# The short unit group of the first layer moved to the front, its spare gate columns holding the router's weights

## The chip, the cores and the metric

The kernel runs on the eight cores of one Trainium2 chip, one batch element a core, with no traffic between cores. The metric is the device time of the slowest core in microseconds (us). The engines of a core are named as in the profile: PE (TensorE matmuls), PEld (TensorE's weight loads), DVE (VectorE), ACT (ScalarE), POOL (GpSimd) and SP (the queue that issues most transfers).

## The reference, cut to what matters

Each core has 128 tokens of 256 features. There are four residual steps: a cross attention, a mixture of experts, a second cross attention, a second mixture of experts. The change touches the first mixture only.

```python
h = _layernorm(x)                                  # (128 tokens, 256)
logits = h @ router_w.T                            # 16 experts
probs = softmax(logits); top 4, normalised to 1 -> comb
g = einsum('nh,ehi->eni', h, w_gate)               # 16 experts of 176 units
u = einsum('nh,ehi->eni', h, w_up)
y = einsum('eni,eih->enh', silu(g) * u, w_down)
routed = einsum('enh,ne->nh', y, comb)
shared = silu(h @ sh_gate) * (h @ sh_up) @ sh_down # 704 units
sg = sigmoid(h @ sh_gate_w)                        # one column
x = x + routed + sg * shared
```

## The kernel before, in words

The 16 x 176 units of the experts and the 704 of the shared part are laid side by side as 3520 units, and cut into groups of `UNITS` = 512: groups 0 to 5 are full and group 6, the last of the layer, has 448. The second layer's 32 x 96 units make groups 7 to 12, all full. Each group has a block of gate weights, one of up weights and one of down weights in HBM.

The products with the gate and up weights are made in fp32r from operands that are split in a high and a low part: high x high, high x low, low x high, each for two halves (k) of the 256 features, so six matmuls for a group's gate (L929) and six for its up weights. ACT makes the high parts of the weights (L403), DVE and POOL the low ones (L313), several groups ahead; the splits of groups 0 to 2 are made during the attention. The tokens' transposed features get their high part from ACT (L472) and their low part from DVE (L637).

What follows for each group j: ACT takes silu of the gate product (`silu(j)`, L487), DVE multiplies by the token's weight of the expert and by the up product, one instruction for each stretch of units with one expert (`gated(j)`, L678), PE transposes the result in four pieces (`turn_units(j)`, L939), ACT copies it out (`units_out(j)`, L493), and PE multiplies with the down weights (`down(j)`, L950), adding over all groups in one PSUM bank.

The order on PE is written out by hand in `experts`: gate of group 0, the router's matmuls (`route`, L910 to L912: three products for each half of the features), up of 0, all of group 1, gate of 2, `turn_units(0)`, up of 2, `turn_units(1)`, `down(0)`, then for each further group its gate and up, the transposes of the group before last and a `down`. Engines wait for each other by counting semaphores: `f_g` counts finished gate products, `f_silu`, `f_u`, `f_gated`, `f_turned`, `f_copied` and `f_down` the others. DVE's `router` waits for the semaphore `r0_logits`, that the last router matmul raises, and makes the weights `comb` from the logits: maximum (L649), shift and scale by the token's 1/deviation (L650, L652), then ACT's Exp (L477, L480), then a chain of small instructions (L654 to L669). ACT loads a table of functions by hand ahead of each change of function: for Exp at L508, after it has taken the root for the 1/deviation (`root`, L408), and for Silu at L510. `gated(0)` needs `comb`, silu and the up product.

SP issues the loads of the weights in the order of the groups. The slot of group j + 6 is that of group j, so its load waits for `f_g` or `f_u` of group j.

The weights of both routers are two stretches of the tensor `late` (36 and 64 columns), split into `r_hi` (L621) and `r_lo` (L622) by DVE.

Of the kernel before, what the change touches and what calls it, by code (L numbers as in the profile page):

```python
# [13 lines left out]
ALU = mybir.AluOpType  # L14
ACT = mybir.ActivationFunctionType
AX = mybir.AxisListType.X
# [7 lines left out]
D = 256  # L24
KT = D // P
# [10 lines left out]
E0, K0, I0, SH = 16, 4, 176, 704  # L36
E1, K1, I1 = 32, 8, 96
UNITS = 512
CHUNKS = UNITS // P
FLAT0, FLAT1 = E0 * I0 + SH, E1 * I1  # L40
G0, G1 = -(-FLAT0 // UNITS), FLAT1 // UNITS
# [6 lines left out]
RING, DOWN_RING = 6, 6  # L48
# [8 lines left out]
N_PROJ = AT_MASK + KT  # L57
AT_IDENT, AT_WV, AT_BV, AT_R0 = 0, P, 2 * P, 3 * P
R0_COLS = E0 + 2
AT_R1 = AT_R0 + KT * R0_COLS  # L60
N_LATE = AT_R1 + KT * E1


FILLS = [(kind, c) for c in range(QUADS) for kind in "kq"]
# [20 lines left out]
LOW_BY = lambda j, p: "P" if j < EARLY_GROUPS or p == PIECES - 1 else "V"  # L85


def units_of(j):
    return min(UNITS, FLAT0 - j * UNITS) if j < G0 else UNITS


def segments(j):

    found, n = [], units_of(j)
    at = 0
    while at < n:
        u = (j if j < G0 else j - G0) * UNITS + at
        if j < G0:
            e = min(u // I0, E0)
            end = (e + 1) * I0 if e < E0 else FLAT0  # L100
        else:
            e = u // I1
            end = (e + 1) * I1
        upto = min(n, at + end - u)
        found.append((at, upto, e))
        at = upto
    return found
# [24 lines left out]
def program(nc, a, out):  # L132
    with ExitStack() as ctx:
# [3 lines left out]
        def sem(name):  # L137
# [46 lines left out]
        hT_hi = sb("hT_hi", [P, KT, P], F32R)  # L184
        hT_lo = sb("hT_lo", [P, KT, P], F32R)
        rout = sb("rout", [P, 6, E1 + 8])
        rcol = sb("rcol", [P, 8])
# [9 lines left out]
        wv, bv = late[:, AT_WV:AT_WV + P], late[:, AT_BV:AT_BV + P]  # L197
        routers = late[:, AT_R0:N_LATE]
        r_hi, r_lo = sb("r_hi", [P, N_LATE - AT_R0], F32R), sb("r_lo", [P, N_LATE - AT_R0], F32R)
        rT = [[part[:, at:end].rearrange("p (k e) -> p k e", k=KT) for part in (r_hi, r_lo)]  # L200
              for at, end in ((0, AT_R1 - AT_R0), (AT_R1 - AT_R0, N_LATE - AT_R0))]
        comb = rout[:, 5, :]

        ps = [ctx.enter_context(nc.psum_tensor(f"ps{i}", [P, UNITS], F32)) for i in range(8)]
# [1 line left out]
        ps_half = (ps[1][:, 0:D], ps[3][:, 0:D])  # L206
        ps_read = ps[0][:, 0:KT * (HEADS + P)].rearrange("p (t n) -> p t n", t=KT)
        ps_o = ps[3][:, 0:D]
        ps_turn, ps_logits = ps[2][:, 0:D], ps[2][:, D:D + E1]
        ps_acc = ps[3][:, 0:D]  # L210

        LD = {n: sem("ld_" + n) for n in ("x", "mem", "proj", "sel", "late", "mask_row", "mask_u8", "gather")}
# [12 lines left out]
        R = [{n: sem(f"r{i}_{n}") for n in names} for i in range(2)]  # L225
# [4 lines left out]
        F = {n: sem("f_" + n) for n in names}  # L230
# [300 lines left out]
        def _(dve):  # L531
            link = Chain(dve, dve_chain)
# [107 lines left out]
            def router(layer, f):  # L640

                r = rstd[:, 2 * layer + 1:2 * layer + 2]
                e, top = (E0, E1)[layer], (K0, K1)[layer]
                pad = 8 - top
                sh, ex, pr, left, cu, cb = (rout[:, j, 0:e + pad] for j in range(6))
                if pad:
                    link.aside(dve.memset(pr[:, e:e + pad], -1.0))
                dve.wait_ge(f["logits"], 1)
                link(dve.tensor_reduce(rcol[:, 0:1], ps_logits[:, 0:e], AX, ALU.max, negate=True))  # L649
                dve.tensor_scalar(sh[:, 0:e], ps_logits[:, 0:e], rcol[:, 0:1], r, ALU.add, ALU.mult).then_inc(f["shift"], 1)  # L650
                if layer == 0:
                    dve.tensor_scalar(rcol[:, 3:4], ps_logits[:, E0:E0 + 1], r, None, ALU.mult).then_inc(f["sg_in"], 1)  # L652
                dve.wait_ge(f["expd"], 1)
                link(dve.reciprocal(rcol[:, 1:2], rcol[:, 1:2]))  # L654
                link(dve.tensor_scalar(pr[:, 0:e], ex[:, 0:e], rcol[:, 1:2], None, ALU.mult))
                link(dve.max(top8[:, :], pr[:, 0:e]))
                if pad:
                    link(dve.memset(top8[:, top:8], -1.0))
                link(dve.match_replace(left, top8[:, :], pr, 0.0))
                link(dve.scalar_tensor_tensor(cu[:, 0:e], pr[:, 0:e], 1.0, left[:, 0:e], ALU.mult, ALU.subtract,  # L660
                                              accum_out=rcol[:, 2:3]))
                link(dve.tensor_scalar(rcol[:, 2:3], rcol[:, 2:3], 1e-9, None, ALU.max))
                link(dve.reciprocal(rcol[:, 2:3], rcol[:, 2:3]))
                if layer == 0:
                    dve.wait_ge(f["expd"], 2)
                    link(dve.tensor_scalar(rcol[:, 4:5], rcol[:, 4:5], 1.0, None, ALU.add))
                    link(dve.reciprocal(rcol[:, 4:5], rcol[:, 4:5]))
                    link.aside(dve.tensor_scalar(comb[:, E0:E0 + 1], rcol[:, 4:5], r, None, ALU.mult))
                link(dve.tensor_scalar(cb[:, 0:e], cu[:, 0:e], rcol[:, 2:3], r, ALU.mult, ALU.mult))  # L669
# [62 lines left out]
        def _(pe):  # L732
# [113 lines left out]
            for i in range(HEADS + LAG):  # L846
                m = i - LAG
# [48 lines left out]
                    m = pe.transpose(ps_turn[:, k * P:(k + 1) * P], rows[:, k * P:(k + 1) * P], ident)  # L896
                m.then_inc(N[i]["turned"], 1)

            def route(layer, f):
                e = (R0_COLS, E1)[layer]  # L900
                pe.wait_ge(routers_split, 1)
                pe.wait_ge(f["hT_lo"], 1)
                hi, lo = rT[layer]
                for k in range(KT):
                    m = three(ps_logits[:, 0:e], hT_hi[:, k, :], hT_lo[:, k, :], hi[:, k, :], lo[:, k, :], k == 0, k == KT - 1)
                m.then_inc(f["logits"], 1)

            def three(o, hi_l, lo_l, hi_r, lo_r, start, stop):

                pe.matmul(o, hi_l, hi_r, start=start, stop=False)  # L910
                pe.matmul(o, hi_l, lo_r, start=False, stop=False)
                return pe.matmul(o, lo_l, hi_r, start=False, stop=stop)  # L912

            def front(j, blocks=(0, 1), rows=None):

                n, slot = units_of(j), j % RING
                for b, bank, free, done in [((0, 0, "silu", "g"), (1, 4, "gated", "u"))[b] for b in blocks]:
                    if rows:
                        pe.wait_ge(rows["hT_hi"], 1)
                    wait_split(pe, j, HALVES * (b + 1) - 1)  # L920
                    if j >= 2:
                        pe.wait_ge(F[free], j - 1)
                    o = ps[bank + j % 2][:, 0:n]
                    steps = [(rows_part, weights_part, k) for rows_part, weights_part in ((hT_hi, w_hi), (hT_hi, w_lo), (hT_lo, w_hi))
                             for k in range(KT)]
                    for i, (rows_part, weights_part, k) in enumerate(steps):
                        if rows and i == 2 * KT:
                            pe.wait_ge(rows["hT_lo"], 1)
                        m = pe.matmul(o, rows_part[:, k, :], weights_part[:, slot, b, k * UNITS:k * UNITS + n],  # L929
                                      start=(i == 0), stop=(i == len(steps) - 1))  # L930
                    m.then_inc(F[done], 1)
# [21 lines left out]

            def experts(first, last, layer):
                front(first, [0], R[layer])
                route(layer, R[layer])
                front(first, [1])
                front(first + 1)
                front(first + 2, [0])
                turn_units(first)  # L960
                front(first + 2, [1])
                for j in range(first, last + 1):
                    if first < j <= last - 2:
                        front(j + 2)
                    if j < last:
                        turn_units(j + 1)
                    down(j, first, last)
# [4 lines left out]
            for k in range(KT):  # L972
                for s in range(KT):
                    m = pe.matmul(ps_turn[:, k * P:(k + 1) * P], centre[:, int(k != s), :], read_t[:, s, :], start=False,  # L974
                                  stop=(k == s == KT - 1), skip_group_check=True)
            m.then_inc(N[1]["turned"], 1)
            for t in range(KT):
                m = pe.transpose(ps_o[:, t * P:(t + 1) * P], read_t[:, t, :], ident)
# [13 lines left out]
            for k in range(KT):  # L992
                m = pe.matmul(o, hT[:, k, :], memT[:, k, :], start=False, stop=(k == KT - 1))
# [10 lines left out]
            for k in range(KT):  # L1004
                m = pe.matmul(ps_turn[:, k * P:(k + 1) * P], mem_c[:, k * P:(k + 1) * P], attT[:, :], start=False, stop=(k == KT - 1),
                              skip_group_check=True)
# [15 lines left out]
def groups_of(gate, up, down):  # L1022

    n = gate.shape[1]
    groups = -(-n // UNITS)
    fill = groups * UNITS - n
    laid = [np.pad(w, ((0, 0), (0, fill))).reshape(KT, P, groups, UNITS).transpose(2, 1, 0, 3).reshape(groups, P, BLOCK)
            for w in (gate, up)]
    laid.append(np.pad(down, ((0, fill), (0, 0))).reshape(groups, CHUNKS, P, D).transpose(0, 2, 1, 3).reshape(groups, P, BLOCK))
    return np.stack(laid, axis=2)  # L1030
# [72 lines left out]
```

## Time and profile before

| what | value |
|---|---|
| time, median of 3 runs (range) | 116.05 us (116.01 to 116.07) |
| time of the profiled execution | 115.92 us |
| its span, slowest core (core 1) | 113.7 us |
| spans of the eight cores | 113.1 to 113.7 us |
| granted TensorE clock | 0.999 to 1.000 of full speed |
| busy share of PE, DVE, ACT, POOL | 93%, 67%, 64%, 36% |

The time of an execution is its slowest core's span and 2.2 us around it (115.92 and 113.7). All times within the execution are microseconds from the start of the span. PE records overlap, since matmuls are pipelined: the distance between the starts of successive ones tells what one costs, not the duration of one.

### The profile page before, as it was taken

What the parts mean: (1) busy time and instruction counts of PE and PEld (TensorE: products, weight loads), DVE (VectorE), ACT (ScalarE), POOL (GpSimd) and SP (SyncE); (2) the same over time, 40 slices, a digit from 0 to 9 for tenths busy, and PEclk for the clock granted to TensorE, in tenths of its full rate; (3) what the DMA queues carried; (4) which work ended last, traced back from release to release, by engine and by line L of the source; (5) the groups of instructions that cost most, each with busy time, mean ns of one, the idle gap of its engine ahead of it and who ended that gap; (6) DMA issues with size and microseconds to landing.
All of it is one profiled execution on the core that took longest, in us unless ns stands there. A gap on an engine that the chain in (4) does not pass through costs nothing.

```text
span 113.7 us, 1806 instructions; the slowest of 8 cores (113.1 to 113.7 us)
## 1 busy us (share of the span) xinstructions
PE 105.9 (93%) x570; PEld 78.3 (69%) x570; DVE 76.3 (67%) x197; ACT 72.5 (64%) x130; POOL 41.1 (36%) x55
## 2 busy tenths in 40 slices
PE   5889999999997899999999999997899999999990
PEld 2334486556653688888888898734687888888870
DVE  0666999465998458999948658673669998240401
ACT  4246947497876189899584954977499997222300
POOL 7981089994524000412422404130000899000000
PEclk9999999999999999999999999999999999999999
DMA  3899999999992027206999999999970000000001
GB/s 87 129 306 288 352 322 366 340 326 359 344 353 75 0 68 206 98 0 187 233 269 310 298 330 326 317 310 324 342 267 6 0 0 0 0 0 0 0 0 46
DMA packets 6784, 21.56 MB, mean 190 GB/s; under 512 B 884, under 2 KB 1784, under 8 KB 6776
## 3 DMA queue, kind: packets, MB, share of 16 engines
q1 hardware_dynamic: 6632, 21.32, 60.1%
q10 hardware_dynamic: 144, 0.13, 0.4%
q8 instruction: 4, 0.07, 0.2%
q14 instruction: 4, 0.03, 0.1%
HBM read 21.32 MB, written 0.13 MB: 189 GB/s over the span
## 4 chain that ended last, share of the span: by engine, by line
PE 84%; DMA 4%; ACT 4%; DVE 3%; issue 1%; SPq 1%; DVEq 0%
PE ps L929 32%; PE ps L950 20%; PE ps L736 5%; PE ps L939 5%; PE ps L787 4%; DMA sel_in<-in_sel 4%; PE ps L776 4%; PE ps L817 4%; PE ps L753 2%; PE ps L801 2%; ACT L522 1%; PE ps L827 1%; PE ps L974 1%; PE ps L798 1%; DVE x L691 1%
## 5 line engine op out<-in xcount | busy, mean ns | idle before, releaser
L313 POOL TENSOR_TENSOR w_lo<-raw,w_hi 128x512 fp32r<-128x512 f32 x19 | 29.1, 1543 | 48.9 <-ACT w_hi L403 46.5
L403 ACT ACTIVATE w_hi<-raw 128x512 fp32r<-128x512 f32 x48 | 27.4, 626 | 0.0
L313 DVE TENSOR_TENSOR w_lo<-raw,w_hi 128x512 fp32r<-128x512 f32 x33 | 26.3, 846 | 1.5 <-ACT w_hi L403 1.4
L950 PE MATMUL ps<-w_down,unitT 128*128 128x256 f32 (+1 forms) x104 | 24.5, 380 | 0.0
L678 DVE SCALAR_TENSOR_TENSOR arena<-arena,rout,ps 128x96 f32<-128x96 f32 (+12 forms) x59 | 15.2, 324 | 11.0 <-ACT arena L487 10.3
L950 PEld LDWEIGHTS ps<-w_down,unitT 128*128 128x128 f32 (+1 forms) x104 | 18.8, 190 | 2.4 <-issue 0.3
L929 PE MATMUL ps<-w_hi,hT_hi 128*128 128x512 f32 (+1 forms) x52 | 18.0, 427 | 0.6 <-ACT hT_hi L472 0.6
L929 PE MATMUL ps<-w_hi,hT_lo 128*128 128x512 f32 (+1 forms) x52 | 16.2, 393 | 0.0
L929 PE MATMUL ps<-w_lo,hT_hi 128*128 128x512 f32 (+1 forms) x52 | 16.2, 392 | 0.0
L736 PE MATMUL ps<-zeros 128*128 128x512 bf16 x42 | 13.7, 423 | 1.5 <-DVE zeros L580 1.2
L487 ACT ACTIVATE arena<-ps,rstd 128x512 f32<-128x512 f32 (+1 forms) x13 | 8.8, 685 | 9.7 <-PE ps L929 9.7
L565 DVE TENSOR_REDUCE neg_max<-ps 128x2 f32<-128x512 f32 x16 | 10.8, 690 | 4.8 <-PE ps L776 4.8
L493 ACT ACTIVATE unitT<-ps 128x512 f32<-128x512 f32 x13 | 7.8, 598 | 6.6 <-PE ps L939 6.2
L435 ACT ACTIVATE arena<-ps 128x512 f32<-128x512 f32 x16 | 9.2, 596 | 4.1 <-PE ps L787 3.9
L929 PEld LDWEIGHTS ps<-w_hi,hT_lo 128*128 128x128 f32 x52 | 9.8, 188 | 2.2
L929 PEld LDWEIGHTS ps<-w_lo,hT_hi 128*128 128x128 f32 x52 | 9.7, 187 | 2.2
L929 PEld LDWEIGHTS ps<-w_hi,hT_hi 128*128 128x128 f32 x52 | 9.3, 189 | 2.7 <-ACT hT_hi L472 1.2
L736 PEld LDWEIGHTS ps<-zeros 128*128 128x128 bf16 x42 | 3.6, 107 | 6.7 <-issue 4.6
L776 PE MATMUL ps<-k_bd,q_st 128*128 128x512 f32 x16 | 7.9, 492 | 0.2
L939 PE MATMUL ps<-late,arena 128*128 128x128 f32 (+1 forms) x52 | 7.8, 272 | 0.0
L939 PEld LDWEIGHTS ps<-late,arena 128*128 128x128 f32 (+1 forms) x52 | 6.4, 140 | 1.7
L787 PE MATMUL ps<-q_st,k_bd 128*128 128x256 f32 x32 | 7.1, 309 | 0.3 <-ACT q_st L425 0.2
(152 smaller groups left out, 113.6 us busy)
## 6 DMA issues: line engine op xcount, KB each, us to landing
raw<-in_weights SPq DMA_DIRECT2D x26, 512.0 KB, 9.1
w_down<-in_weights SPq DMA_DIRECT2D x13, 512.0 KB, 9.2
late<-in_late SPq DMA_DIRECT2D x1, 242.0 KB, 4.0
gather<-in_gather SPq DMA_DIRECT2D x1, 144.0 KB, 11.3
proj<-in_proj ACTq DMA_DIRECT2D x1, 131.0 KB, 3.0
x<-in_x SPq DMA_DIRECT2D x1, 128.0 KB, 2.8
mem<-in_mem SPq DMA_DIRECT2D x1, 128.0 KB, 2.7
out_x<-x SPq DMA_DIRECT2D x1, 128.0 KB, 1.9
```

What stands on the lines that cost most here:

```text
L313: eng.tensor_tensor(piece("lo", j, p), piece("raw", j, p), piece("hi", j, p).bitcast(F32), ALU.subtract).then_inc(lo_done[who], 1)
L403: high = Splitter(act, "A", lambda o, i: act.activation(o, i, ACT.Copy))
L435: act.activation(prob[:, i % PROBS, :], ps_exp(i)[:, :], ACT.Exp, scale=float(HD) ** -0.5).then_inc(A["exp"], 1)
L487: act.activation(gate[:, j % 2, 0:n], ps[j % 2][:, 0:n], ACT.Silu, scale=rstd[:, layer:layer + 1]).then_inc(F["silu"], 1)
L565: dve.tensor_reduce(neg_max[:, c % 2, t, :].rearrange("p (g n) -> p g n", g=PER)[:, pair * PAIR:(pair + 1) * PAIR, ROW_MAX], ps[4 + i % 2] ...
L678: ins = dve.scalar_tensor_tensor(unit[:, j % 2, at:end], gate[:, j % 2, at:end], comb[:, e:e + 1], ps[4 + j % 2][:, at:end], ALU.mult, ALU ...
L736: pe.matmul(ps[bank][:, :], zeros[:, 0:P], zeros[:, :], start=True, stop=True)
L776: pe.matmul(ps[4 + i % 2][:, :], q_st[:, c, t * P:(t + 1) * P], k_bd[:, c, pair * PAIR:(pair + 1) * PAIR, :], start=True, stop=True).then_ ...
L787: m = pe.matmul(ps_exp(i)[:, g * D:(g + 1) * D], k_bd[:, c, pair * PAIR + g, s * P:(s + 1) * P], q2_st[:, c % 2, :], start=True, stop=True)
L929: m = pe.matmul(o, rows_part[:, k, :], weights_part[:, slot, b, k * UNITS:k * UNITS + n], start=(i == 0), stop=(i == len(steps) - 1))
L939: m = pe.transpose(ps[6 + j % 2][0:n, c * P:(c + 1) * P], unit[:, j % 2, c * P:c * P + n], ident)
L950: m = pe.matmul(ps_acc, unitT[0:n, j % 2, u], w_down[0:n, j % DOWN_RING, w], start=(j == first and c == 0), stop=(j == last and c == chunk ...
```

## The change

The 3520 units are cut the other way round: group 0 has 448 (`SHORT`), groups 1 to 6 have 512. The 64 spare columns of group 0 lie between unit 447 and unit 448 of the weights in HBM; in the gate block the first 18 of them hold the 16 columns of the router, the one column of the shared part's gate, and one of zeros. Group 0's gate matmuls are 466 columns wide, so the logits come out in the same PSUM bank as its gate product (`ps[0]`, columns 448 to 465). The six separate matmuls of `route` for layer 0 are gone, and DVE waits for `f_g` in place of `r0_logits`. The first router's weights leave `late`, which falls from 484 to 448 columns, and so `r_hi` and `r_lo` from 100 to 64. The second layer keeps its router matmuls.

```diff
-AT_R1 = AT_R0 + KT * R0_COLS
-N_LATE = AT_R1 + KT * E1
+N_LATE = AT_R0 + KT * E1
...
+SHORT = FLAT0 - (G0 - 1) * UNITS
+
+
 def units_of(j):
-    return min(UNITS, FLAT0 - j * UNITS) if j < G0 else UNITS
+    return UNITS if j else SHORT
+
+
+def first_unit(j):
+    return (j - G0) * UNITS if j >= G0 else max(0, SHORT + (j - 1) * UNITS)
...
-        u = (j if j < G0 else j - G0) * UNITS + at
+        u = first_unit(j) + at
...
-        ps_turn, ps_logits = ps[2][:, 0:D], ps[2][:, D:D + E1]
+        ps_turn, ps_logits = ps[2][:, 0:D], (ps[0][:, SHORT:SHORT + R0_COLS], ps[2][:, D:D + E1])
...
-                dve.wait_ge(f["logits"], 1)
-                link(dve.tensor_reduce(rcol[:, 0:1], ps_logits[:, 0:e], AX, ALU.max, negate=True))
-                dve.tensor_scalar(sh[:, 0:e], ps_logits[:, 0:e], rcol[:, 0:1], r, ALU.add, ALU.mult).then_inc(f["shift"], 1)
+                logits = ps_logits[layer]
+                if layer:
+                    dve.wait_ge(f["logits"], 1)
+                else:
+                    dve.wait_ge(F["g"], 1)
+                link(dve.tensor_reduce(rcol[:, 0:1], logits[:, 0:e], AX, ALU.max, negate=True))
+                dve.tensor_scalar(sh[:, 0:e], logits[:, 0:e], rcol[:, 0:1], r, ALU.add, ALU.mult).then_inc(f["shift"], 1)
...
-                n, slot = units_of(j), j % RING
+                slot = j % RING
                 for b, bank, free, done in [((0, 0, "silu", "g"), (1, 4, "gated", "u"))[b] for b in blocks]:
+                    n = units_of(j) + (R0_COLS if j == b == 0 else 0)
...
             def experts(first, last, layer):
                 front(first, [0], R[layer])
-                route(layer, R[layer])
+                if layer:
+                    route(R[layer])
...
+    def spread(w, axis, between):
+
+        first, rest = np.split(w, [SHORT], axis)
+        pads = [(0, 0), (0, 0)]
+        pads[axis] = (0, UNITS - SHORT - between.shape[axis])
+        return np.concatenate([first, np.pad(between, pads), rest], axis)
```

On PE, at the start of the first layer's experts (the gate of group 0, the router, the up of group 0; `w_hi` and `w_lo` are the weights' parts, `hT_hi` and `hT_lo` the tokens', `r_hi` and `r_lo` the router's), the rows before are:

```order
L929 MATMUL ps<-w_hi,hT_hi 128x512 [waits lo_P,hi_A,r0_hT_hi]
L929 MATMUL ps<-w_hi,hT_hi 128x512
L929 MATMUL ps<-w_lo,hT_hi 128x512 x2
L929 MATMUL ps<-w_hi,hT_lo 128x512 [waits r0_hT_lo]
L929 MATMUL ps<-w_hi,hT_lo 128x512
L910 MATMUL ps<-r_hi,hT_hi 128x18 [waits r0_hT_lo,routers_split]
L911 MATMUL ps<-r_lo,hT_hi 128x18
L912 MATMUL ps<-r_hi,hT_lo 128x18
L910 MATMUL ps<-r_hi,hT_hi 128x18
L911 MATMUL ps<-r_lo,hT_hi 128x18
L912 MATMUL ps<-r_hi,hT_lo 128x18
L929 MATMUL ps<-w_hi,hT_hi 128x512 [waits lo_P,hi_A]
```

In the changed kernel (its L938 is the L929 of before) the same place reads:

```order
L938 MATMUL ps<-w_hi,hT_hi 128x466 [waits lo_P,hi_A,r0_hT_hi]
L938 MATMUL ps<-w_hi,hT_hi 128x466
L938 MATMUL ps<-w_lo,hT_hi 128x466 x2
L938 MATMUL ps<-w_hi,hT_lo 128x466 [waits r0_hT_lo]
L938 MATMUL ps<-w_hi,hT_lo 128x466
L938 MATMUL ps<-w_hi,hT_hi 128x448 [waits lo_P,hi_A]
```

The six matmuls of 18 columns are out, the gate's six are 466 wide in place of 512, and the up's six 448. At the end of the layer the twelve of group 6 go from 448 to 512.

On DVE, at the end of the router and at the first two groups' `gated` (out of the router `comb` is the last part of `rout`; `arena` holds silu and the result), before:

```order
L669 TENSOR_SCALAR rout<-rout,rcol,rstd 128x16
L678 SCALAR_TENSOR_TENSOR arena<-arena,rout,ps 128x176 [waits f_u,f_silu,dve_chain]
L678 SCALAR_TENSOR_TENSOR arena<-arena,rout,ps 128x176
L678 SCALAR_TENSOR_TENSOR arena<-arena,rout,ps 128x160
L678 SCALAR_TENSOR_TENSOR arena<-arena,rout,ps 128x16 [waits f_u,f_silu]
L678 SCALAR_TENSOR_TENSOR arena<-arena,rout,ps 128x176 x2
L678 SCALAR_TENSOR_TENSOR arena<-arena,rout,ps 128x144
```

And in the changed kernel, whose L687 is that line:

```order
L678 TENSOR_SCALAR rout<-rout,rcol,rstd 128x16
L687 SCALAR_TENSOR_TENSOR arena<-arena,rout,ps 128x176 [waits f_u,f_silu,dve_chain]
L687 SCALAR_TENSOR_TENSOR arena<-arena,rout,ps 128x176
L687 SCALAR_TENSOR_TENSOR arena<-arena,rout,ps 128x96
L687 SCALAR_TENSOR_TENSOR arena<-arena,rout,ps 128x80 [waits f_u,f_silu]
L687 SCALAR_TENSOR_TENSOR arena<-arena,rout,ps 128x176 x2
L687 SCALAR_TENSOR_TENSOR arena<-arena,rout,ps 128x80
```

The pieces stay three for group 0 and four for group 1; the third of group 0 has 96 units in place of 160.

## Rows read from the trace of the kernel before

**Rows 1.** The page: busy time of each engine, then ACT's split of the weights.

```profile
PE 105.9 (93%) x570; PEld 78.3 (69%) x570; DVE 76.3 (67%) x197; ACT 72.5 (64%) x130; POOL 41.1 (36%) x55
...
L403 ACT ACTIVATE w_hi<-raw 128x512 fp32r<-128x512 f32 x48 | 27.4, 626 | 0.0
```

**Rows 2.** The chain that ended last: start, length, what.

```profile
38.84 1.67 PE ps L929 x6
...
41.07 5.69 PE ps L929 x24
46.76 0.44 PE ps L939 x4
...
60.67 2.79 PE ps L929 x12
...
63.91 1.73 PE ps L950 x8
65.64 2.42 PE ps L929 x12
...
70.66 3.66 PE ps L950 x16
```

**Rows 3.** Timeline of PEld around the router: start, length, line, what, count.

```profile
39.64 0.42 PEld L929 LDWEIGHTS ps<-w_hi,hT_lo 128*128 128x128 f32 x2
40.11 0.19 PEld L910 LDWEIGHTS ps<-r_hi,hT_hi 128*128 128x128 f32 x1
...
40.79 0.19 PEld L912 LDWEIGHTS ps<-r_hi,hT_lo 128*128 128x128 f32 x1
40.90 0.30 PEld L929 LDWEIGHTS ps<-w_hi,hT_hi 128*128 128x128 f32 x2
41.24 0.42 PEld L929 LDWEIGHTS ps<-w_lo,hT_hi 128*128 128x128 f32 x2
```

**Rows 4.** Timeline of DVE, ACT and SP's queue, router and first silu.

```profile
39.08 0.42 DVE L637 TENSOR_TENSOR hT_lo<-ps,hT_hi 128x256 fp32r<-128x256 f32 x1
...
40.30 1.28 ACT L508 ACT_TABLE_LOAD   x1
...
40.54 2.39 SPq L345 DMA_DIRECT2D raw<-in_weights  x2
40.55 0.06 DVE L647 MEMSET rout<- 128x4 f32 x1
...
41.32 0.29 DVE L650 TENSOR_SCALAR rout<-ps,rcol,rstd 128x16 f32<-128x16 f32 x1
...
41.65 0.22 ACT L477 ACTIVATE rout<-rout 128x16 f32<-128x16 f32 x1
...
42.07 1.28 ACT L510 ACT_TABLE_LOAD   x1
```

**Rows 5.** The three instructions of `gated(0)`, from DVE's timeline of 44.85 to 45.30.

```profile
44.52 1.00 DVE L678 SCALAR_TENSOR_TENSOR arena<-arena,rout,ps 128x176 f32<-128x176 f32 x3
```

**Rows 6.** Timeline: transposes of group 0, what follows them, later ones of groups 2, 6.

```profile
44.59 2.18 ACT L403 ACTIVATE w_hi<-raw 128x512 fp32r<-128x512 f32 x4
...
46.37 0.59 PEld L939 LDWEIGHTS ps<-late,arena 128*128 128x128 f32 x4
...
47.24 0.60 ACT L493 ACTIVATE unitT<-ps 128x512 f32<-128x512 f32 x1 [0.46 <-PE ps L939]
...
48.77 1.60 PEld L950 LDWEIGHTS ps<-w_down,unitT 128*128 128x128 f32 x8
...
50.63 1.11 DVE L678 SCALAR_TENSOR_TENSOR arena<-arena,rout,ps 128x32 f32<-128x32 f32 x4
...
53.17 0.59 PEld L939 LDWEIGHTS ps<-late,arena 128*128 128x128 f32 x4
...
68.15 0.68 DVE L678 SCALAR_TENSOR_TENSOR arena<-arena,rout,ps 128x448 f32<-128x448 f32 x1 [1.14 <-ACT arena L487]
...
69.84 0.54 PEld L939 LDWEIGHTS ps<-late,arena 128*128 128x128 f32 x4
```

More of the change, by code:

```diff
@@ L199, in program @@
         r_hi, r_lo = sb("r_hi", [P, N_LATE - AT_R0], F32R), sb("r_lo", [P, N_LATE - AT_R0], F32R)
-        rT = [[part[:, at:end].rearrange("p (k e) -> p k e", k=KT) for part in (r_hi, r_lo)]
-              for at, end in ((0, AT_R1 - AT_R0), (AT_R1 - AT_R0, N_LATE - AT_R0))]
+        rT = [part[:, :].rearrange("p (k e) -> p k e", k=KT) for part in (r_hi, r_lo)]
         comb = rout[:, 5, :]
@@ L647, in router @@
                     link.aside(dve.memset(pr[:, e:e + pad], -1.0))
-                dve.wait_ge(f["logits"], 1)
-                link(dve.tensor_reduce(rcol[:, 0:1], ps_logits[:, 0:e], AX, ALU.max, negate=True))
-                dve.tensor_scalar(sh[:, 0:e], ps_logits[:, 0:e], rcol[:, 0:1], r, ALU.add, ALU.mult).then_inc(f["shift"], 1)
+                logits = ps_logits[layer]
[5 more added lines that the diff above has]
+                dve.tensor_scalar(sh[:, 0:e], logits[:, 0:e], rcol[:, 0:1], r, ALU.add, ALU.mult).then_inc(f["shift"], 1)
                 if layer == 0:
-                    dve.tensor_scalar(rcol[:, 3:4], ps_logits[:, E0:E0 + 1], r, None, ALU.mult).then_inc(f["sg_in"], 1)
+                    dve.tensor_scalar(rcol[:, 3:4], logits[:, E0:E0 + 1], r, None, ALU.mult).then_inc(f["sg_in"], 1)
                 dve.wait_ge(f["expd"], 1)
@@ L897, in turn, with route @@
                 m.then_inc(N[i]["turned"], 1)
-            def route(layer, f):
-                e = (R0_COLS, E1)[layer]
+            def route(f):
                 pe.wait_ge(routers_split, 1)
                 pe.wait_ge(f["hT_lo"], 1)
-                hi, lo = rT[layer]
+                hi, lo = rT
                 for k in range(KT):
-                    m = three(ps_logits[:, 0:e], hT_hi[:, k, :], hT_lo[:, k, :], hi[:, k, :], lo[:, k, :], k == 0, k == KT - 1)
+                    m = three(ps_logits[1], hT_hi[:, k, :], hT_lo[:, k, :], hi[:, k, :], lo[:, k, :], k == 0, k == KT - 1)
                 m.then_inc(f["logits"], 1)
@@ L1070, in rows @@
         return w.reshape(-1, D)
+    def spread(w, axis, between):
[3 more added lines that the diff above has]
+        return np.concatenate([first, np.pad(between, pads), rest], axis)
+    none = np.zeros((D, 0), np.float32)
     weights = np.concatenate([
-        groups_of(np.concatenate([flat(a["L0_ffn_w_gate"]), a["L0_ffn_sh_gate"]], 1),
-                  np.concatenate([flat(a["L0_ffn_w_up"]), a["L0_ffn_sh_up"]], 1),
-                  np.concatenate([rows(a["L0_ffn_w_down"]), a["L0_ffn_sh_down"]], 0)),
+        groups_of(spread(np.concatenate([flat(a["L0_ffn_w_gate"]), a["L0_ffn_sh_gate"]], 1), 1,
+                         np.concatenate([a["L0_ffn_router_w"].T, a["L0_ffn_sh_gate_w"]], 1)),
+                  spread(np.concatenate([flat(a["L0_ffn_w_up"]), a["L0_ffn_sh_up"]], 1), 1, none),
+                  spread(np.concatenate([rows(a["L0_ffn_w_down"]), a["L0_ffn_sh_down"]], 0), 0, none.T)),
         groups_of(flat(a["L1_ffn_w_gate"]), flat(a["L1_ffn_w_up"]), rows(a["L1_ffn_w_down"]))])
@@ L1087 @@
         np.eye(P, dtype=np.float32), a["L0_xattn_Wv"].T, np.broadcast_to(a["L0_xattn_bv"], (P, P)),
-        turned(np.concatenate([a["L0_ffn_router_w"], a["L0_ffn_sh_gate_w"].T, np.zeros((R0_COLS - E0 - 1, D), np.float32)])), turned(a["L1_ffn_gate_w"])], 1)
+        turned(a["L1_ffn_gate_w"])], 1)
     late = np.ascontiguousarray(late)
```

## The prediction

> **What bounds the kernel now.** First the page, for which engine is full: PE is busy for 93% of the span, the others for 36 to 67% [rows 1]. Then the chain of waits, for whether the place of the change lies on it: from 38.84 to 74.3 us every piece of the chain is PE's, with no issue gap between pieces [rows 2]. So the first layer's experts take as long as PE's list of matmuls, and what leaves that list shortens the kernel, as long as no other engine becomes late for it. Two more views are needed: PE's weight loads around the router, for what the six small matmuls really cost in place [rows 3], and the timelines of DVE and ACT, for how much air each hand-over to PE has [rows 4 to 6]. The reader should see in the latter that nothing waits for the router's result until the transposes of group 0, at 46.37.
>
> **Price of a matmul.** Steady state: twelve of 512 columns take 2.79, so 0.2325 each; twelve of 448 take 2.42, so 0.2017 each [rows 2]. A column is worth (0.2325 - 0.2017)/64 = 0.48 ns, and a matmul of 466 columns 0.2104.
>
> **1. The six router matmuls go.** The pairs of weight loads in a full stream of 512 columns follow each other by 2 x 0.2325 = 0.465. From 39.64, without a router, the up block's first pair would load at 40.11 and its second at 40.575; it loads at 41.24 [rows 3]. The six cost 41.24 - 40.575 = 0.66 in place. They follow each other by 0.11, and the rest is the change from wide to narrow and back. I take -0.66.
>
> Here a rule of the Trainium skill speaks against the change: TensorE: Matmul & The Clock Gate, Back-to-back issue gap, gives a lone matmul N/2.4 + 2.5 ns, with a floor of about 25 ns. By it six of 18 columns would be worth an estimated 0.15, and the whole change about -0.10. The trace shows 0.11 for each; the same page (LDWEIGHTS) puts a load of 128 columns at 128/1.2 = 107 ns, and that the trace agrees with.
>
> **2. The gate of group 0 carries 18 more columns.** 6 x 18 x 0.48 ns = +0.05.
>
> **3. The 64 columns move from group 6 to group 0.** Twelve matmuls lose 0.031 each early, -0.37, and twelve gain it late, +0.37: nothing in the sum. In between PE runs ahead by 0.66 - 0.05 + 0.37 = 0.98 of where it was; that is what the other engines must keep up with. The down products have four pieces either way, and only which group's last has 64 rows changes. `gated` has as many pieces in each group as before, only of other widths.
>
> **4. Split of the router's weights, and `late`.** DVE casts and subtracts 64 columns in place of 100, and `late` is 18 KB shorter. Both are done before the chain enters the experts and are not on it; nothing in the sum, 0 to -0.05 for the range.
>
> **Does the router's result come in time?** The obvious reading is that the logits come 0.13 + 0.66 earlier, so everything behind them does. The rows say otherwise. The last gate matmul would now end about 40.4, but DVE's maximum can only follow its memset (40.55 + 0.06) and would start about 40.64. The shift, at 41.32 + 0.29 = 41.61 before, would then be done about 41.14. But ACT loads its Exp table from 40.30 to 41.58, which hangs on the variance of x and not on the logits. So Exp goes from 41.65 to 41.60: a gain of 0.05 where the logits gain 0.47. All behind it keeps its distance: the Silu table (42.07 + 1.28), then DVE's small chain, then `gated(0)` at 44.52 for 1.00, until 45.52 [rows 4, 5]. Its third piece has 64 columns less: a 448-column piece takes 0.68 [rows 6] and the three of 512 columns together take 1.00, so a column is worth at most about 1 to 1.5 ns, and I take 0.07. New end: 45.52 - 0.05 - 0.07 = 45.40. PE sees it some 0.04 later (the chain's gaps between engines are 0.02 to 0.05), at 45.44.
>
> PE now loads for the transposes of group 0 at 46.37 [rows 6], less 0.98: 45.39. So an air of 0.8 us shrinks to about nothing, a wait of 0.05. It costs less than that, since PE loads weights about 0.23 ahead of the matmul that uses them: the load at 46.37 belongs to the start of the last wide matmul. With a load of 0.19 taken from 45.44, the first transpose can start at 45.63, which is about when it would in an unbroken stream (46.37 + 0.23 - 0.98 = 45.62). I put 0.01 on this, with bounds of 0 and 0.15.
>
> **The next hand-overs.** ACT copies out group 0 after four splits that end at 44.59 + 2.18 = 46.77, and waited for PE before, until 47.24. PE's transposes now come 0.97 earlier; ACT is free about 46.7 (0.05 from the tables, 0.04 from a narrower silu) and becomes the later one. The copy moves from 47.24 to about 46.7, ends at 47.3, and `down(0)` asks for it at 48.77 - 0.97 = 47.8: 0.5 of air. `gated(2)` ends at 50.63 + 1.11 = 51.74, perhaps 0.1 sooner; its transposes ask at 53.17 - 0.97 = 52.2: 0.45 to 0.55 of air. `gated(6)` gets 64 columns more, 68.15 + 0.68 becomes 0.07 longer, and is asked for at 69.84: 1.0 of air, both shifted alike by then [rows 6]. Transfers: the weights of group 6 are issued when `f_g` counts group 0, at 40.54 [rows 4]. That is 0.13 earlier, and the up's 0.98 earlier. ACT's splits never waited for a load: idle 0.0 before L403 [rows 1]. From the end of the layer on all is as before, shifted.
>
> **A hand-over ahead of these.** The gate's fifth matmul needs `hT_lo`, done at 39.08 + 0.42 = 39.50 [rows 4]. Its weights load at 39.64 [rows 3], and with four narrower matmuls ahead at 39.55. That is as good as even; a wait of 0.03 there would be absorbed by the wait above.
>
> **Sum.** -0.66 + 0.05 + 0.01 = -0.60. The profiled execution (115.92, span 113.7) would become 115.32 and 113.1. It lies 0.13 under the median, so on the median 116.05 the forecast is **115.45**. From no change a measurement here can tell about 0.2%, 0.23 us.
>
> **Rivals.**
> *The router's path becomes the bound* at the transposes of group 0: if the Exp does not gain its 0.05, if the narrower piece gains nothing, or if a stalled PE pays a refill, as at 38.84, where six matmuls take 1.67 in place of 1.40 [rows 2]. For it: the air is nil by my own sum. Against: at worst 0.05 + 0.07 + 0.27, less the lead of the loads. That gives back 0.15 to 0.35: 115.6 to 115.8, say 115.7. Chance 0.13.
> *The change wins nothing that can be measured.* The small matmuls would have filled time in which PE must wait anyway, for `gated(0)` or in the pipeline. It takes 0.4 of wait at one of the hand-overs above, each of which has 0.45 or more of air but the first. Or the six are worth their columns alone: 18 columns at 0.48 ns are 0.01, all six 0.05, which point 2 pays back; the 0.66 at the router would then be a gap that stays. The 0.11 from load to load speaks against it, and I give it 0.02 of this rival's chance. (By the Trainium skill's page named above, Back-to-back issue gap, the time would be an estimated 115.95.) 115.85 to 116.1, say 115.95. Chance 0.06 in all.
> *Slower: 466 columns don't run at the rate of 448 and 512.* No matmul of this width is in the trace. The sum turns when each of the six takes 0.10 more than 0.21, and the f32 rate, which the down products have (eight records of 256 columns in 1.73, two records for a product, so 1.7 ns a column [rows 2]), would add 6 x 466 x 1.2 ns = 3.4 us: about 118.8; at a start-up of 0.15 each, 116.35. Against: 448 and 512 lie on both sides, and even the widths of 18 run at the pace of their weight loads. Chance 0.03; with other ways to end slower 0.04.
> *As forecast,* 115.3 to 115.6: chance 0.77.
>
> **How the numbers follow.** The likeliest case gives 115.45. Below, another 0.05 of point 4 and some 0.1 for the step from one core's trace to the slowest core of other runs give 115.25; above, 115.75 takes in most of the first rival. What lies outside has about 0.15. Faster by over 0.23 (under 115.82): the forecast and nearly all of the first rival, 0.89. Within: 0.07. Slower: 0.04.
>
> **What would show it.** In the profile after: the gate's six weight-load pairs of group 0 at 0.42 and the up's at 0.40, nothing between them; the Exp of the router no more than 0.1 earlier against `hT_hi`; the transposes of group 0 at about 0.97 nearer to 38.84, with a short wait for DVE ahead; the transposes of group 6 0.6 nearer. I am wrong if PE shows an idle of over 0.1 at the transposes of group 0 or at a `down`, if the pairs at 466 columns are above 0.45 apart, or if the gap at the router was something else than the six matmuls and stays.

## The result and the profile after

| | before | changed |
|---|---|---|
| median of 17 runs | 116.05 us (115.73 to 116.31) | 115.71 us (115.39 to 116.04) |
| ratio to before, 95% interval | | 0.9975 (0.9964 to 0.9985) |
| span of the profiled execution | 113.7 us | 113.5 us |

The kernel became faster by about 0.3 us: 0.29 by the ratio (0.17 to 0.42 by its interval), 0.34 by the two medians. The forecast was 0.60 less and a range of 115.25 to 115.75. The median lies in the range, close to its upper end, but the gain is only about half of what was forecast, and the missing 0.26 to 0.31 needs a cause.

The page of the changed kernel's profile answers to [rows 1]: PE is as full as before, and ACT's splits wait for no load.

```profile
PE 106.1 (94%) x564; PEld 78.0 (69%) x564; DVE 75.5 (67%) x197; ACT 72.2 (64%) x130; POOL 44.0 (39%) x55
...
L408 ACT ACTIVATE w_hi<-raw 128x512 fp32r<-128x512 f32 x48 | 27.4, 625 | 0.0
```

The chain that ended last, through the first layer's experts (start, length, what; L938 is L929 of before, L948 is L939, L959 is L950), to be laid beside [rows 2]:

```profile
38.95 6.98 PE ps L938 x30
45.93 0.44 PE ps L948 x4
...
48.20 1.92 PE ps L959 x8
50.12 3.00 PE ps L938 x12
53.12 0.44 PE ps L948 x4
...
65.22 2.80 PE ps L938 x12
...
70.62 3.47 PE ps L959 x16
74.09 0.02 issue
74.11 0.43 DVE x L700
```

Before, `down(0)` and the twelve wide matmuls behind it stood in the chain as

```profile
49.04 1.73 PE ps L950 x8
50.77 2.78 PE ps L929 x12
```

From the first wide matmul to the first transpose it took 46.76 - 38.84 = 7.92 before and takes 6.98 now: -0.94. Group 6 takes 2.80 where it took 2.42: +0.38. So far this is the forecast. Three pieces differ that the forecast left alone. The eight records of `down(0)` take 1.92, not 1.73: +0.19. The twelve wide matmuls behind them take 3.00, not 2.78 or, as in later groups, 2.79: about +0.21. The last two downs take 3.47, not 3.66: -0.19. Together -0.94 + 0.38 + 0.19 + 0.21 - 0.19 = -0.35, and the chain as a whole, from 38.84 and 38.95 to the addition to x, went from 35.50 to 35.16: -0.34. All eight cores have these three pieces to within 0.01 us, before and after.

PE's weight loads behind the transposes of group 1, in the changed kernel:

```profile
47.93 1.17 PEld L959 LDWEIGHTS ps<-w_down,unitT 128*128 128x128 f32 x6
49.42 0.29 PEld L959 LDWEIGHTS ps<-w_down,unitT 64*128 64x128 f32 x2 [0.33 <-issue]
50.05 0.30 PEld L938 LDWEIGHTS ps<-w_hi,hT_hi 128*128 128x128 f32 x2 [0.33 <-ACT w_hi L408]
50.39 0.41 PEld L938 LDWEIGHTS ps<-w_lo,hT_hi 128*128 128x128 f32 x2
```

The reader should see two gaps of 0.33, one ahead of the load with 64 rows and one behind it, where loads otherwise follow each other within 0.05. The view puts the second down to ACT's split of weights, the semaphore that came last. But ACT's splits of group 3 had been done at 46.7, and the low parts that DVE makes, of which group 3's are the first three, by 49.55 at the latest:

```profile
46.46 3.09 DVE L318 TENSOR_TENSOR w_lo<-raw,w_hi 128x512 fp32r<-128x512 f32 x5
```

Before, the same 64-row load stood at the end of the layer:

```profile
72.44 0.84 PEld L950 LDWEIGHTS ps<-w_down,unitT 128*128 128x128 f32 x4
73.61 0.29 PEld L950 LDWEIGHTS ps<-w_down,unitT 64*128 64x128 f32 x2 [0.33 <-issue]
74.23 0.11 PEld L736 LDWEIGHTS ps<-zeros 128*128 128x128 bf16 x2 [0.33 <-issue]
74.82 0.20 PEld L896 LDWEIGHTS ps<-late,x 128*128 128x128 f32 x2 [0.47 <-DVE x L691]
```

Both gaps were there too, but the second fell in the time in which PE waited for x and only multiplied zeros.

### The profile page after: what moved, and what is told of

It is laid out like the page before. It is cut to its first block, busy times and chain, and to the rows that moved or that the text cites. A ratio compares the mean times of both kernels' runs of the same rounds, so it can differ in the third digit from the quotient of the medians.

```text
span 113.4 us, 1793 instructions; the slowest of 8 cores (112.8 to 113.5 us)
## 1 busy us (share of the span) xinstructions
PE 106.3 (94%) x564; PEld 78.1 (69%) x564; DVE 75.5 (67%) x197; ACT 72.1 (64%) x130; POOL 44.0 (39%) x55
## 4 chain that ended last, share of the span: by engine, by line
PE 89%; ACT 4%; DVE 3%; issue 1%; DVEq 0%
PE ps L938 33%; PE ps L959 20%; PE ps L745 9%; PE ps L948 5%; PE ps L796 4%; PE ps L785 4%; PE ps L826 4%; PE ps L762 2%; PE ps L810 2%; ACT L527 1%; PE ps L836 1%; PE ps L984 1%; PE ps L807 1%; DVE x L700 1%; PE ps L844 1%
## 5 line engine op out<-in xcount | busy, mean ns | idle before, releaser
L318 POOL TENSOR_TENSOR w_lo<-raw,w_hi 128x512 fp32r<-128x512 f32 x19 | 32.0, 1697 | 45.6 <-ACT w_hi L408 43.3
L318 DVE TENSOR_TENSOR w_lo<-raw,w_hi 128x512 fp32r<-128x512 f32 x33 | 25.8, 830 | 1.6 <-ACT w_hi L408 1.5
L959 PE MATMUL ps<-w_down,unitT 128*128 128x256 f32 (+1 forms) x104 | 24.5, 380 | 0.0
L687 DVE SCALAR_TENSOR_TENSOR arena<-arena,rout,ps 128x96 f32<-128x96 f32 (+10 forms) x59 | 15.2, 326 | 11.5 <-ACT arena L492 10.8
L959 PEld LDWEIGHTS ps<-w_down,unitT 128*128 128x128 f32 (+1 forms) x104 | 18.8, 190 | 2.4 <-issue 0.3
L938 PE MATMUL ps<-w_hi,hT_hi 128*128 128x512 f32 (+2 forms) x52 | 18.0, 427 | 0.6 <-ACT hT_hi L477 0.6
L938 PE MATMUL ps<-w_lo,hT_hi 128*128 128x512 f32 (+2 forms) x52 | 16.3, 394 | 0.0
L938 PE MATMUL ps<-w_hi,hT_lo 128*128 128x512 f32 (+2 forms) x52 | 16.2, 393 | 0.0
L745 PE MATMUL ps<-zeros 128*128 128x512 bf16 x42 | 14.2, 436 | 1.6 <-DVE zeros L585 1.2
L938 PEld LDWEIGHTS ps<-w_hi,hT_hi 128*128 128x128 f32 x52 | 9.3, 189 | 3.0 <-ACT hT_hi L477 1.2
L938 PEld LDWEIGHTS ps<-w_lo,hT_hi 128*128 128x128 f32 x52 | 9.8, 188 | 2.3
L938 PEld LDWEIGHTS ps<-w_hi,hT_lo 128*128 128x128 f32 x52 | 9.8, 188 | 2.3
L948 PE MATMUL ps<-late,arena 128*128 128x128 f32 (+1 forms) x52 | 7.8, 272 | 0.0
L948 PEld LDWEIGHTS ps<-late,arena 128*128 128x128 f32 (+1 forms) x52 | 6.4, 139 | 1.7
```

The lines of the kernel that those rows point to most:

```text
L318: eng.tensor_tensor(piece("lo", j, p), piece("raw", j, p), piece("hi", j, p).bitcast(F32), ALU.subtract).then_inc(lo_done[who], 1)
L687: ins = dve.scalar_tensor_tensor(unit[:, j % 2, at:end], gate[:, j % 2, at:end], comb[:, e:e + 1], ps[4 + j % 2][:, at:end], ALU.mult, ALU ...
L745: pe.matmul(ps[bank][:, :], zeros[:, 0:P], zeros[:, :], start=True, stop=True)
L948: m = pe.transpose(ps[6 + j % 2][0:n, c * P:(c + 1) * P], unit[:, j % 2, c * P:c * P + n], ident)
L959: m = pe.matmul(ps_acc, unitT[0:n, j % 2, u], w_down[0:n, j % DOWN_RING, w], start=(j == first and c == 0), stop=(j == last and c == chunk ...
```

## The experiments

Two theories. **H, height:** going from weights with 128 rows to 64 costs 0.19, and back 0.21, because the weight loads are not made ahead over that change; moved into the middle of the layer, the way back is on the path. **S, splits:** the gap behind `down(0)` is a wait for the split of group 3, as its row says, because PE now comes 0.9 earlier. All ratios are to the kernel before, run on the same chip. Each is known to 0.1 to 0.2% only (0.12 to 0.25 us), so that small differences between two experiments rest on their chains.

**Full rows in the changed kernel.** Both in the transposes and in the down product of a short group:

```diff
-                    n = min(P, units_of(j) - c * P)
+                    n = P
```

> The changed kernel, but the last piece of group 0's transposes and down product takes all 128 rows (the 64 more meet zero weights). Theory H (height): the two records with 64 rows of weights cost 0.19 going in and 0.21 coming out, since weight loads are not made ahead over a change of height; both go, the down of group 0 falls from 1.92 to 1.73 in the chain and the matmuls behind it from 3.00 to 2.80: 0.40 less than the changed kernel, 115.3, ratio to before 0.994. Theory S (splits): the 0.21 behind the down is a wait for the split of group 3's weights, because PE now comes earlier; it stays, and 0.19 at most is won.

Measured: ratio 0.9943 (0.9928 to 0.9958), 115.23 in median beside 115.92 for before. The 0.0032 between this ratio and that of the changed kernel is 0.37 us; the chain up to the addition to x is 34.77 long, 0.39 shorter than in the changed kernel. Its pieces around `down(0)`:

```profile
47.79 0.44 PE ps L948 x4
48.23 1.73 PE ps L959 x8
49.96 2.80 PE ps L938 x12
```

and the weight loads at that place, without a gap:

```profile
47.96 1.60 PEld L959 LDWEIGHTS ps<-w_down,unitT 128*128 128x128 f32 x8
49.58 0.41 PEld L938 LDWEIGHTS ps<-w_hi,hT_hi 128*128 128x128 f32 x2
```

Here PE comes to group 3 earlier still, at 49.58 and not 50.05, and does not wait. Theory S is out.

**Full rows in the kernel before** (the same edit, at group 6).

> The kernel before with the same edit at group 6, the last of the layer. Theory H: only the way in is paid there, as PE waits for x behind it: the sixteen records of the last two downs fall from 3.66 to 3.47, 0.19 less than before, about 115.86, ratio 0.998. Theory S says nothing of the height: 0, or the same 0.19 for another reason; what tells them apart is the other run.

Ratio 0.9985 (0.9974 to 0.9996), 0.17 us. In its chain the last downs read as H has it:

```profile
70.80 3.47 PE ps L950 x16
```

**The move alone.** The units are cut as in the changed kernel, with no router columns among them; `route` stays:

```diff
 def units_of(j):
-    return min(UNITS, FLAT0 - j * UNITS) if j < G0 else UNITS
+    return UNITS if j else SHORT
...
-        u = (j if j < G0 else j - G0) * UNITS + at
+        u = first_unit(j) + at
```

> The kernel before with group 0 short and groups 1 to 6 full, the router's matmuls kept. Theory H: the way in (0.19) only changes its place, the way out (0.21) is now paid: 0.21 slower than before, 116.26, ratio 1.002. Theory S: PE is only 0.37 ahead in the middle of the layer, and the gap behind the first down shrinks or is gone: within 0.1 of before.

Ratio 1.0021 (1.0009 to 1.0033): slower by 0.24 us. The chain has the two terms, and the shorter matmuls of group 0 ahead of them:

```profile
38.98 1.49 PE ps L936 x6
...
41.04 5.53 PE ps L936 x24
...
48.83 1.92 PE ps L957 x8
50.76 3.00 PE ps L936 x12
...
71.22 3.47 PE ps L957 x16
```

So half of the change, taken by itself, is a loss. PE is only some 0.4 ahead here, and the gap behind the 64-row load is 0.33 as with 0.9: it doesn't depend on how early PE comes. The chain up to the addition to x is 35.74 long, 0.24 longer than before.

**The router's matmuls alone.**

```diff
-                route(layer, R[layer])
+                if layer:
+                    route(layer, R[layer])
```

> The kernel before without the router's six matmuls of the first layer; the first 17 columns of group 0's gate product stand for the logits, so the routing of that layer is not computed. It measures the term that was priced at 0.66. Both theories: 0.66 less, 115.39, ratio 0.9943, if the rows around the router were read rightly; 0.56 less if only the six distances of 0.11 count (115.5); Theory S would have some of it come back behind the first down, since PE is 0.66 ahead there: then 0.45 less.

Ratio 0.994 (0.9922 to 0.9958), 0.70 us. In the chain the first thirty wide matmuls, which took 7.92 with the router between them, take

```profile
38.97 7.27 PE ps L930 x30
```

0.65 less: the term of 0.66 stands. The down products are as before (1.73 for `down(0)`, 3.66 for the last two).

**The 64-row piece made first of `down(0)`'s four.**

```diff
-                for c in range(chunks):
+                order = [3, 0, 1, 2] if j == 0 else range(chunks)
+                for at, c in enumerate(order):
```

> The changed kernel, with the 64-row piece of group 0's down product made first of its four and not last. Theory H: a change of height costs the same wherever it stands, in and out; the 0.40 stay, the time is that of the changed kernel (ratio to before 0.997), but the gap behind the down moves into it: the matmuls behind it take 2.80, the down's eight 2.1. Theory S: the gap stays where it was, at the first matmul behind the down, and the down keeps 1.92.

Ratio 0.9979 (0.9966 to 0.9992), as the changed kernel, and the down and the matmuls behind it take 4.92 together, as there. The gap behind the load moved with it, and the wide matmuls behind the down are back at 2.80:

```profile
48.25 2.12 PE ps L960 x8
50.37 2.80 PE ps L938 x12
```

```profile
48.18 0.29 PEld L960 LDWEIGHTS ps<-w_down,unitT 64*128 64x128 f32 x2 [0.17 <-issue]
48.80 1.16 PEld L960 LDWEIGHTS ps<-w_down,unitT 128*128 128x128 f32 x6 [0.33 <-issue]
49.99 0.41 PEld L938 LDWEIGHTS ps<-w_hi,hT_hi 128*128 128x128 f32 x2
```

**Three more such pieces, with 64 rows and with 96.** Full rows in group 0, and in `down`:

```diff
-                    n = min(P, units_of(j) - c * P)
+                    n = 64 if j in (2, 3, 4) and c == chunks - 1 else P
```

> The changed kernel with all 128 rows in group 0, and the last piece of the downs of groups 2, 3 and 4 made with 64 rows only (64 units of each are left out of the result). Theory H: three passages in and out, 3 x 0.40 = 1.2 above the kernel with full rows, whose ratio to before was 0.994: about 116.4, ratio 1.0045. Theory S: these groups' weights are long split; no change.

Ratio 1.0052 (1.0032 to 1.0071): 0.0109 above the kernel with full rows, 1.26 us for three passages, where 1.2 was expected. The chain up to the addition to x is 1.14 longer than with full rows. Its pieces at the three of them:

```profile
58.21 1.92 PE ps L959 x8
60.13 3.00 PE ps L938 x12
...
63.57 1.92 PE ps L959 x8
65.49 3.01 PE ps L938 x12
...
68.94 1.92 PE ps L959 x8
70.86 0.59 PE ps L948 x4
```

Behind the third stand four transposes and not wide matmuls, and they take 0.59 in place of 0.44: the way out costs 0.15 there.

> The same with 96 rows in place of 64 (32 units of each of the three groups are left out). Theory H leaves two cases open: if what counts is the half of the array that the load covers, 96 rows are as 128 and nothing is lost (ratio 0.994); if any height under 128 counts, 1.2 are lost as with 64 (ratio 1.0045).

Ratio 0.9926 (0.9904 to 0.9948), so no loss. The load with 96 rows is recorded as one of 128, and the chain shows no step:

```profile
57.94 1.60 PEld L959 LDWEIGHTS ps<-w_down,unitT 128*128 128x128 f32 x8
59.57 0.41 PEld L938 LDWEIGHTS ps<-w_hi,hT_hi 128*128 128x128 f32 x2
```

So it is not a height under 128 as such: 96 rows cost no more than 128, and 64 do. Both of these runs keep full rows in all transposes, so that the cost belongs to the down product.

**A later router.** The changed kernel with full rows, and two more small DVE instructions in the first layer's router:

```diff
                 link(dve.tensor_scalar(rcol[:, 2:3], rcol[:, 2:3], 1e-9, None, ALU.max))
+                if layer == 0:
+                    link(dve.tensor_scalar(rcol[:, 2:3], rcol[:, 2:3], 1e-9, None, ALU.max))
+                    link(dve.tensor_scalar(rcol[:, 2:3], rcol[:, 2:3], 1e-9, None, ALU.max))
```

> The changed kernel with full rows in group 0, and two more small instructions of DVE in the first layer's router (the floor under the sum of the weights is taken three times), 0.19 each, 0.38 in all. The prediction held that gated(0) now has no air before the transposes of group 0. If so, all but a little is lost: some 0.3 to 0.38 above the kernel with full rows, ratio to before 0.997. If the air of 0.8 of the kernel before were still there, nothing.

Ratio 0.9967 (0.9954 to 0.9979), 0.0024 or 0.28 us above the kernel with full rows. That is a little less than the forecast's 0.30 to 0.38, and the chain's transposes of group 0, 0.44 elsewhere, read

```profile
45.90 0.66 PE ps L951 x4
```

with, among the weight loads, a wait of the kind that the prediction asked for:

```profile
45.89 0.42 PEld L951 LDWEIGHTS ps<-late,arena 128*128 128x128 f32 x4 [0.47 <-DVE arena L690]
```

Of 0.38 of delay some 0.25 to 0.28 reach the end, so the air at that place is about 0.1 us with full rows, and in the changed kernel, which is the same up to there; it was 0.8 before.

## Why the prediction was wrong, and where it was right

**Point 1, the router's matmuls at -0.66: right.** With only them out the chain is 0.65 shorter and the time 0.70. The rival that gave the six their columns alone is refuted by this. The prediction's estimated 0.15 for the six came from what the Trainium skill's TensorE: Matmul & The Clock Gate, Back-to-back issue gap, gives for a lone matmul; the same section says that this under-counts in a stream with weight loads when there are few columns, and the 0.65 agrees with that. The 0.11 is the distance from load to load: the record of each load lasts 0.19 [rows 3], so it is the spacing that is near the Trainium skill's 107 ns.

**Point 2, 466 columns: right.** The pairs of weight loads of the first block stand about 0.43 apart and those of the up block 0.41; the sum had 0.42 and 0.40. The rival in which this width runs slower is out:

```profile
39.27 0.40 PEld L938 LDWEIGHTS ps<-w_lo,hT_hi 128*128 128x128 f32 x2
39.70 0.41 PEld L938 LDWEIGHTS ps<-w_hi,hT_lo 128*128 128x128 f32 x2
40.13 0.40 PEld L938 LDWEIGHTS ps<-w_hi,hT_hi 128*128 128x128 f32 x2
40.55 0.40 PEld L938 LDWEIGHTS ps<-w_lo,hT_hi 128*128 128x128 f32 x2
```

Up to the first transposes the chain gained 0.94 where points 1 to 3, with the 0.01 for the wait, have 0.97: 0.03 of error.

**Point 3, the move, "nothing in the sum": this step failed.** I counted columns, and for the down products I counted pieces: "only which group's last has 64 rows changes". It was the change that mattered. The piece of 64 rows has a way in and a way out. The way in (0.19) went from the end of the layer to its middle and cancels; the way out was hidden behind the wait for x before, and costs 0.21 now. That is 0.21 of the 0.26 that the chain is short of the forecast; the rest is the 0.03 above and 0.01 to 0.02 of rounding. The move alone measured +0.24, full rows take it away together with the way in (0.37 of an expected 0.40), and with three more such pieces it comes three times. So one of the named signs failed as well: the transposes of group 6 were to come 0.6 nearer to the first matmul, and came 0.15 nearer (from 70.22 - 38.84 to 70.18 - 38.95); only the last two downs give 0.19 back. And a sign of being wrong, an idle of over 0.1 at a `down`, did appear: PE's weight loads stand still for 0.33 at `down(0)`, though not for another engine.

The signs of it stood in the trace of before: the last two downs took 3.66, while the eight records of an ordinary one take 1.73, twice which is 3.46 [rows 2]. The second layer, whose groups are all full, shows the same pair without the 0.19:

```profile
107.47 3.47 PE ps L950 x16
```

I read the 3.66 and did not ask for its 0.20.

**That the median lies in the range is luck.** The upper end of 115.75 was set to take in most of the first rival, the router's path, whose 115.7 is also nearest to the measured 115.71. That rival's mechanism did not happen; a cost that stood in no term and no rival filled its place. The lower end has a slip: 0.05 and 0.1 below 115.45 are 115.30, not 115.25; nothing hangs on it.

**Does the router come in time: right, but for one detail.** Counted from the features' high part (38.40 before, 38.51 after), Exp went from 3.25 to 3.20, and `gated(0)` takes 0.93 in place of 1.00. DVE's maximum was to follow its memset, at 40.64 in the times of before, which is 40.75 here; it started at 40.64, level with the memset. Nothing came of that, since Exp waits for its table:

```profile
40.42 1.28 ACT L513 ACT_TABLE_LOAD   x1
...
40.64 0.17 DVE L658 TENSOR_REDUCE rcol<-ps 128x1 f32<-128x16 f32 x1
...
41.71 0.22 ACT L482 ACTIVATE rout<-rout 128x16 f32<-128x16 f32 x1
```

```profile
44.58 0.93 DVE L687 SCALAR_TENSOR_TENSOR arena<-arena,rout,ps 128x176 f32<-128x176 f32 x3
```

All times here lie 0.11 later than in the trace of before; with that, the end of `gated(0)` at 45.51 is the forecast's 45.40. PE's load for the transposes stands at 45.56, with no wait of DVE's named, where a short one was forecast. So the first rival, the router's path as the bound, was close, and did not come true; the run with the later router shows about 0.1 of air.

**The other hand-overs: right.** No `down` and no other transposes of the first layer show a wait for another engine. The rival "nothing that can be measured" is about as near in time (its 115.95 is 0.24 from 115.71, the forecast 0.26), but by none of its mechanisms: the 0.66 are gained, and 0.21 is paid at another place.

**A kernel that beats both** came out of it: full rows in the changed kernel, 0.9943 of before, about what the forecast of 115.45 had promised (0.9948). In part that is chance: of the 0.73 by which its chain is shorter than before, 0.19 is the way in, which the kernel before pays and the forecast did not count.

## What to carry to other kernels

Moving a ragged piece of work is not free because its size stays the same: list what each of its instructions does to its neighbours, and ask which of these costs was hidden where it stood. Where the short operand is padded with zeros and what meets them is finite, run the last piece at full height. A row whose time differs from its sisters' by a few per cent (3.66 for two of 1.73) is a question to be answered before a sum is made on it. And when a view names a releaser for a gap, see when that work was done.

## What the runs showed of the hardware

A pair of 64-row weight loads lasts 0.29, hardly less than a pair of 128 rows behind a gap (0.30). With that the Trainium skill agrees (TensorE: Matmul & The Clock Gate, LDWEIGHTS): the time goes by columns, and the rows don't matter. What rows change is when a load may start: 0.33 of no load on either side of a change between 64 and 128 rows, against at most 0.05 without one. That costs PE 0.19 on the way in, and on the way out 0.21 ahead of wide matmuls and 0.15 ahead of transposes. The same page of the Trainium skill has it (The mechanism) that loads are pulled ahead of running matmuls when their rows don't conflict or they go to the background buffer. The gaps here are what it would look like if neither applied between 64 rows and 128; what in the engine holds the load back, no run shows. 96 rows behaved as 128.

POOL's splits of groups 3 and 4 became slower and DVE's faster, without an effect on the end. POOL's took 1.44 and 1.30 before, in the changed kernel

```profile
46.86 5.54 POOL L318 TENSOR_TENSOR w_lo<-raw,w_hi 128x512 fp32r<-128x512 f32 x2 [11.33 <-ACT w_hi L408]
```

5.54 for the two, while DVE's five fell from 4.20 to 3.09. The kernel with the router's matmuls alone taken out has the same pattern (5.57), so it does not take the new cut; with the move alone the two took 2.63 and 1.39. What decides between the patterns is not shown.
